# A branch hint in TensorE's pass loops, VectorE's masks in a new order, and the row normalisation on ScalarE

**Profiler page.** How to read it: one execution, slowest core, us unless ns; L and a number is a source line. 1 busy time by engine, 2 the same in 40 slices (tenths; PEclk the granted TensorE clock), 3 DMA queues, 4 the chain that set the end, 5 groups by cost and what they waited for, 6 DMA issues and landing times. The chain is left out here.

```text
span 2431.5 us, 79550 instructions
## 1 busy us (share of the span) xinstructions
PE 2128.5 (88%) x34180; PEld 2093.7 (86%) x34180; DVE 2161.1 (89%) x2398; ACT 1993.6 (82%) x1981; POOL 90.7 (4%) x72
## 2 busy tenths in 40 slices
PE   7604999999999899998999999998989999999996
PEld 6503989998999899998999999998989988999996
DVE  4597999999889999999999999989999998988776
ACT  2235889888888898888889888888888988899995
POOL 0062000000000000000000000000000000000000
PEclk9856999999999999999999999999999999999998
DMA  8648776666555666666656666656556566623220
GB/s 300 208 188 316 256 245 228 231 210 226 182 187 188 222 215 193 194 193 216 196 186 202 212 211 195 195 194 222 190 189 205 187 223 193 193 82 111 77 55 19
DMA packets 236613, 470.18 MB, mean 193 GB/s; under 512 B 14656, under 2 KB 23104, under 8 KB 236224
## 3 DMA queue, kind: packets, MB, share of 16 engines
q1 hardware_dynamic: 231600, 447.53, 56.3%
q0 software_dynamic: 4352, 16.78, 2.0%
q10 hardware_dynamic: 272, 0.13, 0.0%
HBM read 438.83 MB, written 25.56 MB: 191 GB/s over the span
## 5 line engine op out<-in xcount | busy, mean ns | idle before, releaser
L385 ACT ACTIVATE big<-big,d_all 128x1024 int8<-128x1024 f32 x1792 | 1889.5, 1137 | 164.9 <-PE acc L747 162.0
L747 PE MATMUL acc<-big 128*128 128x130 f16 x32768 | 1955.0, 222 | 40.2 <-DVE big L549 20.2
L747 PEld LDWEIGHTS acc<-big 128*128 128x128 fp8e5 x32768 | 1929.7, 99 | 55.0 <-issue 50.9
L543 DVE SCALAR_TENSOR_TENSOR big<-big,AT 128x1024 uint32<-128x1024 uint32 x512 | 626.5, 1224 | 157.5 <-ACT big L385 118.6
L549 DVE SCALAR_TENSOR_TENSOR big<-AT,big 128x1024 uint32<-128x1024 uint32 x512 | 624.3, 1219 | 26.2 <-DVE big L543 0.5
L712 PE MATMUL tp<-ident,nat 128*128 128x128 f32 x1024 | 165.4, 287 | 227.3 <-DVE nat L464 109.2
L712 PEld LDWEIGHTS tp<-ident,nat 128*128 128x128 f32 x1024 | 114.4, 146 | 235.5 <-issue 232.3
L535 DVE TENSOR_SCALAR big<-big,d_all 128x1024 uint8<-128x1024 f32 x256 | 190.2, 743 | 0.0
L464 DVE TENSOR_SCALAR nat<-raw 128x2048 fp8e4<-128x2048 int32 x128 | 176.3, 1381 | 6.8 <-DMA raw<-in_adj_dram 6.8
L466 DVE TENSOR_SCALAR nat<-raw 128x2048 uint8<-128x2048 int32 x128 | 177.0, 1383 | 0.0
L479 DVE SCALAR_TENSOR_TENSOR AT<-AT,tp 128x512 uint32<-128x512 uint32 x224 | 152.8, 682 | 0.2
(11 more groups left out here) (46 smaller groups left out, 342.8 us busy)
## 6 DMA issues: line engine op xcount, KB each, us to landing
raw<-in_adj_dram SPq DMA_DIRECT2D x256, 1024.0 KB, 6.2
big<-v_parts SPq DMA_DIRECT2D x512, 260.0 KB, 3.5
v_parts<-big SPq DMA_DIRECT2D x16, 1040.0 KB, 4.2
big<-s_rows SPq DMA_DIRECT2D x32, 512.0 KB, 4.7
AT<-in_x_dram SPq DMA_DIRECT2D x16, 512.0 KB, 4.0
big<-in_x_dram POOLq DMA_DIRECT2D x8, 1024.0 KB, 8.5
out_dram<-big POOLq DMA_DIRECT2D x8, 1024.0 KB, 6.9
big<-in_L_gnn_W_dram SPq DMA_DIRECT2D x2, 128.0 KB, 2.6
```

What stands on the lines that cost most here:

```text
L385: ins = nc.scalar.activation(sgn[:, g % NB, b, :], srow[:, h % 2, :], ACT.Sign, bias=dflat[:, r:r + 1], scale=-1.0)
L543: nc.vector.scalar_tensor_tensor(out=word(sgn, g % NB), in0=word(sgn, g % NB), scalar=EDGE[plane], in1=edges(g), op0=ALU.bitwise_and, op1= ...
L747: return nc.tensor.matmul(acc[:, k, o:o + 2 * VO], m[:, g % NB, b, t * P:(t + 1) * P], Vr[:, v:v + 2 * VO], start=opens, stop=False, skip_ ...
```

**Starting point.**

| what | value |
|---|---|
| median of 3 runs | 2429.58 us (2426.62 to 2431.9) |
| the profiled execution | 2433.28 us, its span 2431.5 us |
| TensorE matmuls, weight loads | 2128.5 us (88%), 2093.7 us (86%) |
| VectorE, ScalarE, GpSimd | 2161.1 us (89%), 1993.6 us (82%), 90.7 us (4%) |
| mean granted TensorE clock | 0.949 of full speed |
| matmuls of the masks | 32768 in 1955.0 us |
| ScalarE's signs | 1792 in 1889.5 us |
| VectorE's two masks | 512 in 626.5 us, 512 in 624.3 us |

**Computes.**

```python
# x: (8192, 256) f32, adj: (8192, 8192) int32, W: (4, 256, 64), a: (4, 128)
xt = jnp.einsum('ni,hio->hno', x, W)
src = jnp.einsum('hnf,hf->hn', xt, a[:, :64])
dst = jnp.einsum('hnf,hf->hn', xt, a[:, 64:])
e = leaky_relu(src[:, :, None] + dst[:, None, :], 0.2)
e = jnp.where((adj > 0)[None], e, -jnp.inf)
h_prime = jnp.einsum('hij,hjf->hif', softmax(e, axis=2), xt)
x = layernorm(x + h_prime.transpose(1, 0, 2).reshape(8192, 256))   # (x - mean) / sqrt(var + 1e-5)
```

**Patch.** TensorE's two pass loops are opened with a hint for the branch that closes them. `masks_of` waits until the words of its own group are written, no longer for all the words written before it in VectorE's order, and `rest_of` waits the same way; the masks come first in each group, ahead of the compares (which are now those of the next group), the `keep` and the `convert`. The wait of `keep` is written for that order. Rows are normalised by ScalarE as scale times row plus shift, in groups 12 to 15 of the next chunk's first pass, with the shift made by two more GpSimd instructions; before, VectorE did it in groups 13 and 14.

```diff
+    PE = [mybir.EngineType.PE]
...
# GpSimd, in deviation(c)
+                nc.gpsimd.tensor_scalar(shift[:, :], mv[:, :, 0], -1.0, None, ALU.mult).then_inc(shift_done, 1)
+                pool.wait_ge(pow_done, 2 * c + 2)
+                pool.wait_ge(shift_done, 2 * c + 1)
+                nc.gpsimd.tensor_tensor(out=shift[:, :], in0=shift[:, :], in1=rstd[:, :], op=ALU.mult).then_inc(shift_done, 1)
...
# ScalarE
+            def normalise(c, ts):
+                act.wait_ge(shift_done, 2 * c + 2)
+                for t in ts:
+                    nc.scalar.activation(y[:, t, :], y[:, t, :], ACT.Identity, bias=shift[:, t:t + 1],
+                                         scale=rstd[:, t:t + 1]).then_inc(norm_done, 1)
...
+                        if g in (12, 13, 14, 15) and h == 0 and not first:
+                            normalise(c - 1, (2 * g - 24, 2 * g - 23))
...
+            normalise(NC - 1, range(T))
...
# VectorE, in keep
-                    dve.wait_ge(neg_done, n - (g - u // 2 - 1) % NG + 4)
+                    z = (g - u // 2) % NG
+                    dve.wait_ge(pos_done if z == 0 else neg_done, n + 1 if z == 0 else n - z + 5)
...
-            def rest_of(n, g, plane):
+            def rest_of(n, g, plane, kept):
+                dve.wait_ge(at_done, kept)
...
-            def normalise(c, ts):
-                dve.wait_ge(pow_done, 2 * c + 2)
-                for t in ts:
-                    nc.vector.tensor_scalar(y[:, t, :], y[:, t, :], mv[:, t, 0:1], rstd[:, t:t + 1],
-                                            ALU.subtract, ALU.mult).then_inc(norm_done, 1)
...
# VectorE, in chunk
-                kept = NG + 2 if first else UN * (c + 1) + 2 - sum(
-                    len(kept_at(False, after_first, z)) for z in range(3))
+                last = [UN * c + 2 * g + 4 for g in range(NG)]
...
-                        if scalar_blocks(g) < B:
-                            compares(n, g, h)
+                        masks_of(n, g, plane, c * H * HALF + h * HALF + (g + 1) // 2, last[g])
+                        if ended and g == 1:
+                            high(p, 0)
+                        if g < NG - 1:
+                            if scalar_blocks(g + 1) < B:
+                                compares(n + 1, g + 1, h)
                         for k in kept_at(first, after_first, s):
                             if k < 0:
                                 keep(UN * (c + 1) + k, k + UN, plane, first, n, g)
-                                kept = kept + 1
+                                last[(k + UN) // 2] = UN * (c + 1) + k + 3
                             elif more:
                                 keep(UN * (c + 1) + k, k, 1 - plane, False, n, g)
-                                kept = kept + 1
-                        masks_of(n, g, plane, c * (NP // NC) * HALF + h * HALF + (g + 1) // 2 + 0, kept)
-                        if ended and g == 1:
-                            high(p, 0)
+                                last[k // 2] = UN * (c + 1) + k + 3
...
-                        rest_of(n, g, plane)
+                        rest_of(n, g, plane, last[g])
...
-                            if g == 13:
-                                normalise(c - 1, range(0, 4))
-                            if g == 14:
-                                normalise(c - 1, range(4, T))
...
-            normalise(NC - 1, range(T))
...
# TensorE
-            with pe.Fori(H, NP - H) as p:
+            with nc.Fori(H, NP - H, engines=PE, hint_back_edge=True) as p:
...
-            with pe.Fori(NP - H, NP) as p:
+            with nc.Fori(NP - H, NP, engines=PE, hint_back_edge=True) as p:
```

More of the change, by code:

```diff
@@ L65, in gat_residual_norm @@
         half = sb("half", [P, T], fp32)
+        shift = sb("shift", [P, T], fp32)
         big = sb("big", [P, 24144], fp32)
@@ L147, in gat_residual_norm @@
         pow_done = sem("pow_done")
+        shift_done = sem("shift_done")
         norm_done = sem("norm_done")
```

**Estimate beforehand.** TensorE closely bounds the 24 first-loop passes, then VectorE caps the gain: 68.2 to 63.7 us a pass saves 108 us, plus about 10 from the other loop and first four passes, less 2 or 3: 2312 us, range 2275 to 2350.

**Effect.** Change in run time: -2.4%.

The kernel after takes 2369.62 us (median of 4 runs, 2367.08 to 2371.47) against 2428.1 us before in the same series: ratio 0.9756, 95% interval 0.9739 to 0.9773. That is 58.5 us less, where some 116 us less were forecast (2428.1 to 2312); the time lies 19.6 us above the range.

A forecast was written before the change was run, and what follows sets the result against it.

The forecast's parts named there:

- This step of the forecast: TensorE's first pass loop: the hint removes most of the branch-back wait and slow restart, some 6.5 us a boundary.
- the move of the normalisation to ScalarE: Row normalisation: moving it takes 5.5 us of 8.8 passes off VectorE, 0.6 us each.
- the case in which the hint fails: First pass loop: boundary stays and ScalarE's eight normalising instructions delay the signs, about 2440 us; slower was given 0.04.
- VectorE as the next limit: First pass loop: VectorE caps the gain, needing about 62.6 us a pass against TensorE's 61.7.
- the handover of the accumulators: TensorE's wait, 2.28 us in the first four passes already; with it a pass was forecast at 63.7 us.
- the first mask's wait for the kept words: VectorE's masks: narrower wait and new order remove most of 14.0 us idle in 8.8 passes, 1.6 us each.
- 2 or 3 us back: Kernel's end: ScalarE's last normalisation and the longer GpSimd chain cost 2 or 3 us.

**Why the forecast was right in direction and wrong in size.**

**The main cause of the measured gain is the hint.** TensorE stood 3.1 to 6.2 us, 4.6 on average, at the branches back of its first pass loop, 101.8 us in 22 waits between 600 and 2300 us. After one of 4.98 us it restarted with a granted clock of 0.85 in the next 8.71 us, so in part at the lower of its two levels (1.2 in place of 2.4 GHz), and the 128 matmuls that take 7.44 us at the full clock took those 8.71 us. After the change that wait is no longer in the list, and the granted clock of a plain pass was 1.00 in place of 0.97 to 0.98. With the hint alone put into the old kernel the time was 2365.9 us against 2430.9, 65.0 us less; with everything but the hint it was 2436.7 us, 5.8 us more. This step of the forecast held.

**The main cause of the missing half is where ScalarE normalises.** This is the step of the forecast that failed: it booked the move of the normalisation to ScalarE as relief for VectorE, 0.6 us a pass or some 14 us in 24 passes, and gave ScalarE's side no price inside the passes. Measured, the move cost 55 us. In the kernel after, ScalarE came to its first rows in group 12, 0.8 us before VectorE had the moments, and stood 7.95 us until GpSimd's four small instructions had made the shift. Its signs feed VectorE's masks and those feed TensorE, so the chunk's first pass took 72.9 us, against 64.1 to 64.7 us for its plain neighbours. With the normalisation put back on VectorE that pass took 67.3 us and the kernel 2314.5 us; with the same ScalarE instructions two groups later, where the wait was 0.97 us, the pass took 67.2 us and the kernel 2329.1 us. So 55 us were lost by the move, about 40 of them by the wait (the time of the whole change is from another series, whose kernel before was 2.8 us faster). Even with the wait nearly gone the move did not pay: 14.6 us remain, of which 2.1 us lie at the end; the cause of the others stays open.

**Why the pass could not absorb the wait.** ScalarE needed 7.38 us of every 7.71 us for signs and so gains only 0.33 us in two groups on TensorE. When ScalarE stopped behind the signs of group 12, at 1340.0 us, TensorE was about to start group 10 (1340.41 us). The three groups in hand lasted TensorE until 1351.93 us; but the signs of group 13 came only after 7.95 us of waiting, 1.09 us of rows and 3.21 us of signs, and its two masks after that, so that TensorE started group 13 at 1355.37 us, 3.44 us late, and with a reserve of 0.33 us in two groups nothing of this is made up in the three groups left of the pass; further waits for VectorE of 1.40, 0.53 and 0.60 us follow up to the next pass. The forecast did name ScalarE's small reserve, but only in the case in which the hint fails; in fact the hint held and the delay came all the same.

**VectorE as the next limit: right in two passes of four.** The forecast had VectorE cap every pass, with 62.6 us of work and 63.7 us with the handover of the accumulators. That is an average over unequal passes. Stretches of one pass each, before the change (two plain passes with the chunk's first pass between them) and with hint and new order but the normalisation on VectorE (a plain pass, the chunk's first and second); columns: stretch and length, busy us of TensorE's matmuls, its weight loads, VectorE, ScalarE and GpSimd, granted clock, DMA share, GB/s; in brackets the numbers of instructions:

```profile
989.28:1057.48 68.20, 63.54 (x1056) 63.22 (x1056) 62.37 (x65) 60.37 (x61) 0.00 (x0) 0.98 0.62 196
1057.48:1129.01 71.53, 64.27 (x1056) 63.27 (x1057) 68.00 (x89) 60.37 (x60) 4.07 (x4) 0.98 0.62 204
1129.01:1197.20 68.19, 64.18 (x1060) 63.80 (x1060) 62.59 (x67) 60.42 (x61) 0.00 (x0) 0.98 0.64 209
```

```profile
1209.30:1273.77 64.47, 62.90 (x1059) 61.80 (x1057) 58.12 (x63) 60.22 (x61) 0.00 (x0) 1.00 0.61 203
1273.77:1341.05 67.28, 63.01 (x1056) 61.85 (x1057) 67.28 (x90) 60.18 (x60) 3.65 (x3) 1.00 0.66 213
1341.05:1405.40 64.35, 62.24 (x1059) 61.80 (x1057) 64.03 (x70) 60.09 (x60) 0.90 (x1) 1.00 0.70 228
```

With hint and new order and the normalisation on VectorE, VectorE had no idle time in the chunk's first pass (67.28 us of 67.28) and next to none in the second (64.03 of 64.35): there it was the limit. In the plain pass it worked only 58.12 us of 64.47, and TensorE 62.90. The whole change's plain passes came to 64.1 to 64.7 us, close to the forecast 63.7, but there TensorE's own work was the larger term; its short waits for VectorE were at the start of the pass, around the handover. TensorE's waits are now nearly all put down to VectorE (73.4 us between 600 and 2300 us), though the long one in a chunk's first pass goes back to ScalarE. Removing the first mask's wait for the kept words (the adjacency bits that `keep` writes) gave what the trace of before promised: VectorE's idle time ahead of the two masks other than for signs, 14.0 and 6.5 us in 600 us, went to 3.7 and 0.2. The new order's worth with the hint on is the step from the hint alone, 2365.9 us, to the kernel with hint and new order but VectorE's old normalisation, 2314.5 us: 51 us. What the order is worth without the hint was not measured by itself.

**The sum.** From the kernel before: the hint 65 us less, the order of the masks 51 us less, the normalisation on ScalarE 55 us more (the last step compares with the series of the kernel after). The forecast of 2312 us comes close to the time of the first two without the third, 2314.5 us, but that is partly luck. From the transpose that opens the first of the loop's 24 passes to the one that opens the last, a pass took 69.5 us on average before the change and 65.0 us with the first two steps, where the forecast had 68.2 and 63.7: it left out the longer first passes of chunks on both sides, and the difference of 4.5 us came out right all the same.

**The end.** The forecast gave 2 or 3 us back there, and this held: from the start of the last moments to the issue of the store it went from 6.29 us to 8.35 us.

**What to carry to other kernels.**

When work moves to an engine that feeds the limiting chain, price the wait in front of it, not only its busy time: find when its operand is ready and when the engine will come to it in order, and put it behind that point. Moving the same instructions two groups later was worth 40 us here, and leaving the work where it was would have been worth 55. Count passes of unequal work apart: a limit that holds on average need not hold in any of them. A wait that a loop's branch back adds in every pass is worth removing, but the engine that waits next takes part of the gain back: here the new order of VectorE's work was worth another 51 us with the branch wait gone. Whether it is worth anything ahead of that was not measured.

**What was not expected of the hardware.**

GpSimd's smallest instructions took up to eleven times as long in a pass as at the end of the execution. The shift's first instruction, eight elements per partition, took 2.92 us in the middle of a pass with VectorE at work, and 0.26 us at the end of the same execution with VectorE idle; the one behind it took 0.97 us and 0.21 us. The power for the deviation, 1.68 us, was the same in both places. In the timeline of the kernel after, its last microseconds:

```profile
2350.91 0.24 POOL L327 TENSOR_SCALAR rstd<-mv 128x8 f32<-128x8 f32 x1 [189.21 <-DVE mv L619]
2351.24 1.68 POOL L329 TENSOR_TENSOR rstd<-rstd,half 128x8 f32<-128x8 f32 x1
2353.00 0.26 POOL L330 TENSOR_SCALAR shift<-mv 128x8 f32<-128x8 f32 x1
2353.41 0.21 POOL L333 TENSOR_TENSOR shift<-shift,rstd 128x8 f32<-128x8 f32 x1 [0.15 <-POOL shift L330]
```

The chain from the moments to the shift thus takes 7.1 us in a pass (1340.83 to 1347.91 us) and 2.9 us at the end (2350.71 to 2353.62 us). That VectorE's work is what stretches it was not tested by itself. The Trainium skill's page "SBUF — State Buffer", section "SBUF: two separate sides", says that VectorE instructions with two SBUF inputs and GpSimd instructions that read SBUF take turns on one shared port pair, each for a whole instruction; VectorE's masks are such instructions, and the trace agrees with it as far as one pair of lines goes: the 0.97 us instruction began at 1346.94 us, inside VectorE's mask of 1346.63 to 1347.85 us, and ended 0.06 us after it.

A taken branch back cost 4.6 us of TensorE's time on average (3.1 to 6.2 us) in the loop with transposes; in the one without, two of the last four passes opened after 3.23 and 3.21 us without a releaser. In the kernel after the longest wait without a releaser, 600 to 2300 us, is 0.7 us. With the hint alone two such waits of 2.7 and 3.1 us are left in the last four passes, at the 35th matmul of a pass and not at its head; what they are stays open. The Trainium skill's page "Runtime: NRT & Kernel Launch", section "Instruction fetch mechanics", says that a taken branch to instructions that are no longer held forces their fetch before execution goes on; the wait of 4.98 us with no releaser at the head of a pass, and its absence under the hint, agree with that, but no trace here shows the fetch itself.
